# Four transformer layers of cross attention: the softmax of four heads runs two chunks ahead of the transposes

## The chip, the cores and the metric

The kernel runs as one program on all 8 cores of a Trainium2 chip, two dies of four cores. Each core computes one of the 8 batch entries by itself; nothing is exchanged. The metric is the device time of the slowest core in microseconds.

## The reference

Four layers follow each other. `x` is (8, 112, 512), the context is (8, 375, 512); all is float32.

```python
# L0 and L3: keys and values from context and x together, 16 heads of 32
q = latents @ q_w + q_b
kv = concat([context, latents]) @ kv_w + kv_b
attn = softmax(where(mask, q k^T / 32, -inf)); h = (attn @ v) @ out_w + out_b + latents
x = gelu_tanh(rmsnorm(h, w) @ mlp_w1 + b1) @ mlp_w2 + b2 + latents
# L1: two attentions with 16 heads of 128 and one extra bias key, then an MLP with exact gelu
x = x + attend(layernorm(x), context, ...)   # twice
x = x + gelu(layernorm(x) @ w_fc1 + b) @ w_fc2 + b
# L2: 16 heads of 32 over the context, with a boolean mask, then an MLP with gelu_tanh
x = x + attend(layernorm(x), context, ...)
x = x + gelu_tanh(layernorm(x) @ fc_w + b) @ proj_w + b
```

## The kernel before

**Precision.** Most products are made of three passes over a high and a low part of each operand (`mm3`, lines 542 to 546). Every weight unit is 128x2048 floats. It arrives by DMA in two halves, ScalarE writes its high part (`split`, line 728) and VectorE its low part (line 888). Queries, first MLP products, transposes and the products of probabilities and values use plain float32.

**Order.** `make_plan` writes one list of steps by hand. Each engine walks the same list and issues its own part of each step, strictly in that order; semaphores connect the engines. So where a step stands in the list sets its place in four queues at once. Queues of DMAs follow from it: `place_units` gives each weight unit one of 12 slots of SBUF, in the order of first use, and SyncE loads a unit when the last reader of its slot is done.

**The groups.** Group 0 is L0's attention, groups 1 to 8 are L1's two attentions, group 9 is L2's, group 10 is L3's. A group has four chunks (`GC`) of 128 columns. In L0, L2 and L3 a chunk holds four heads of 32, and `wide_attention` (line 109) orders its steps:
- `scores` of a chunk come in two parts of two heads, each head in one of two banks of PSUM (`S_B`). VectorE adds the mask, reduces to the minimum and writes the row to `prob` (line 934), which frees the bank. `prob` has eight rows, as many as two chunks of four heads.
- `exps` is ScalarE's exponential with its sum (line 784). `norm` is VectorE's reciprocal and multiplication (lines 942, 946).
- `turn` is the transpose of one tile of up to 128 keys for four heads on TensorE (line 619), into bank `T_B` or `Q_B` by turns, and the copy by ScalarE into `turned`. L0 and L3 have four tiles, L2 three. It waits until all four heads are normalised and until the bank's last user is copied.
- `pv` is the product with the values (line 640) for one tile. `attended` makes the high half of the result on ScalarE and the low half on VectorE (line 866).
- `out` is the product with the output weights, 3 passes of 512 columns. It waits for both halves of `attended` and for the split of its half of the output weights.

**Before the chunks** stands `first_scores`: the scores and the softmax of chunk 0. In the loop the scores of chunk c+1 stand among the transposes of chunk c, its normalisation right behind, and the transposes of c+1 follow the values' product of c. Each `out` comes one chunk late. Through `keys` and `filler`, L0's attention has keys and values of L1 between its chunks. L2 has splits of L3's value weights, L3 the split of its own output weights in chunk 0. `boundary` (line 186) orders the steps between a product's end and the next layer part; `mlp` (line 171) those of an MLP.

Lines of mm3: 544 is high by high, 545 high by low, 546 low by high; 602 is scores, 619 is turn, 640 is pv.

Of the kernel before, what the change touches and what calls it, by code (L numbers as in the profile page):

```python
# [32 lines left out]
GC = 4  # L33
# [52 lines left out]
def make_plan():  # L86
# [22 lines left out]
    def wide_attention(g, keys=(), splits=(), filler=(), between=()):  # L109


        last = len(OF[g].tiles) - 1
        for c in range(GC - 1):
            put(("turn", g, c, 0), ("turn", g, c, 1), ("scores", g, c + 1, 0))
            if c > 0:
                put(("attended", g, c - 1))
            put(*[("turn", g, c, t) for t in range(2, last + 1)])
            put(("exps", g, c + 1, 0), ("scores", g, c + 1, 1), ("exps", g, c + 1, 1), ("norm", g, c + 1, 0), ("norm", g, c + 1, 1))
            if c < len(splits):
                put(*splits[c])  # L120
            if keys:
                put(("keys", *keys[c]))
            if c > 0:
                put(("out", g, c - 1))
            put(*[("pv", g, c, t) for t in range(last + 1)])
        c = GC - 1
        put(("attended", g, c - 1), ("turn", g, c, 0), ("turn", g, c, 1), *filler)
        if keys:
            put(("keys", *keys[c]))
        put(("out", g, c - 1), ("turn", g, c, 2))  # L130
        for t in range(last + 1):
            put(("pv", g, c, t))
            if t == 0 and last == 3:
                put(("turn", g, c, 3))
        put(("attended", g, c), *between, ("out", g, c))
# [53 lines left out]

    def first_scores(g):  # L190

        if OF[g].nh == 1:
            return [("scores", g, 0), ("other queries", g), ("exps", g, 0), ("norm", g, 0)]
        return [(kind, g, 0, part) for part in (0, 1) for kind in ("scores", "exps")] + [("other queries", g), ("norm", g, 0, 0), ("norm", g, 0, 1)]
# [9 lines left out]
    first = first_scores(0)  # L204
    put(*first[:2], ("keys", 0, 2), *first[2:], ("keys", 0, 3), ("resid", 0), ("values", 0, 0), ("values", 0, 1))
    split(("k", 1))
    put(("values", 0, 2), ("values", 0, 3))
    wide_attention(0, [(1, c) for c in range(GC)], [both(("o", 0)), both(("v", 1))], [("values", 1, 0)], [("values", 1, 1)])
# [14 lines left out]
    boundary(4, [("values", 9, 1)], [("query", 9), *first_scores(9), ("values", 9, 2)])  # L223
# [911 lines left out]
```

How the kernel before makes its waits and increments, by code:

```python
        @block.sync  # L482
        def _(sp):
            for unit in UNITS:
                slot, old = HOME[unit]
                if old is not None:
                    sp.wait_ge(*slot_free(old))
                for piece, arrived in enumerate(raw_in[slot]):
                    if unit[0] == "ctx":
                        ks = slice(2 * piece, 2 * piece + 2)
# [2 lines left out]
                        continue  # L493
                    half = slice(piece * WT // 2, (piece + 1) * WT // 2)
                    sp.dma_start(raw_of(unit)[:, half], w_d[WEIGHTS.index(unit)][:, half]).then_inc(arrived, 16)
                if unit == ("k", 0):
                    sp.dma_start(mask_i[0:LQ, 0:LC].bitcast(I32), mask_int_d.broadcast_to([LQ, LC])).then_inc(mask_i_in, 16)
                    sp.dma_start(x[0:LQ, :], x_d).then_inc(x_in, 16)
                    sp.dma_start(prob[0:LQ, 7, :].bitcast(U8)[:, 0:LC], mask_bool_d.broadcast_to([LQ, LC])).then_inc(mask_b_in, 16)
                    sp.dma_start(value_rows[0:8, 0, :], value_rows_d[0]).then_inc(rows_in, 16)
                    sp.dma_start(value_rows[0:8, 1, :], value_rows_d[1]).then_inc(rows_in, 16)
            sp.wait_ge(added, len(ADDS))
            sp.dma_start(out_d, x[0:LQ, :]).then_inc(out_done, 16)
            sp.wait_ge(out_done, 16)
# [2 lines left out]
        @block.gpsimd  # L508
# [23 lines left out]
                    g = item[1]
                    pool.wait_ge(prepared, 2)
                    if g >= 2 and OF[g - 2].kind == "bias":
```

## Time and profile before

| | |
|---|---|
| median of 3 runs | 551.43 us (550.58 to 551.54) |
| profiled execution | 549.31 us |
| its span, slowest core (core 5) | 547.5 us |
| spans of the eight cores | 543.8 to 547.5 us |
| TensorE busy | 502.3 us, 92% |
| VectorE busy | 309.8 us, 57% |
| ScalarE busy | 294.4 us, 54% |
| mean granted clock of TensorE, core 5 | 0.956 |

Busy times are those of core 5. In the chain of work that ended last each step is followed back to what released it. A timeline row that carries a bracket tells how long the engine had stood still before it and who released it. Consecutive instructions of one kind are merged into one row with a count; matrix instructions overlap a little, so the next row can start before the one above ends. A granted clock of 1.00 is 2.4 GHz, 0.50 is 1.2 GHz.

### The profile page before, as it was taken

How to read it: one execution, taken by the hardware profiler on the slowest of the kernel's cores; microseconds unless marked ns; L12 is line 12 of the kernel's file. 1: busy time of each engine (PE TensorE's matmuls, PEld its weight loads, DVE VectorE, ACT ScalarE, POOL GpSimd, SP SyncE). 2: the span in 40 equal slices, each digit the busy share in tenths (PEclk: the TensorE clock that was granted, in tenths of full speed). 3: DMA queues.
4: the chain of work that ended last, by engine and by line, in shares of the span. 5: the costliest groups of instructions: out<-in, count | busy, mean ns of one | idle time of the engine just before them, and what ended most of it. 6: DMA issues, size and time to landing. Idle time of an engine off the chain costs nothing.

```text
span 547.5 us, 8826 instructions; the slowest of 8 cores (543.8 to 547.5 us)
## 1 busy us (share of the span) xinstructions
PE 502.3 (92%) x3224; PEld 427.6 (78%) x3224; DVE 309.8 (57%) x681; ACT 294.4 (54%) x634; POOL 14.5 (3%) x33
## 2 busy tenths in 40 slices
PE   3799998989989999999999999898988998988697
PEld 3577777868879899888999999787756887755595
DVE  2656823765565657744656567376455374575263
ACT  2447734664565656735565556365365464466261
POOL 0000000010000000010000000000000100000000
PEclk9989898999999999999999999999769998978799
DMA  8997037991511909380544539589920189620000
GB/s 242 280 315 237 0 127 224 255 304 49 181 51 22 280 7 269 117 248 1 148 159 133 176 103 280 172 210 332 239 82 2 43 261 299 203 75 1 2 1 18
DMA packets 24281, 84.19 MB, mean 154 GB/s; under 512 B 3088, under 2 KB 3968, under 8 KB 24240
## 3 DMA queue, kind: packets, MB, share of 16 engines
q1 hardware_dynamic: 22976, 81.17, 48.6%
q0 software_dynamic: 976, 2.08, 1.9%
q8 instruction: 28, 0.46, 0.4%
q10 hardware_dynamic: 288, 0.37, 0.2%
q14 instruction: 13, 0.11, 0.1%
HBM read 83.37 MB, written 0.23 MB: 153 GB/s over the span
## 4 chain that ended last, share of the span: by engine, by line
PE 60%; issue 26%; DVE 5%; ACT 5%; DMA 2%; SPq 1%; POOL 0%; POOLq 0%
PE bank L544 12%; PE bank L546 12%; PE bank L545 11%; PE bank L675 9%; PE bank L586 5%; PE bank L602 4%; PE bank L619 3%; PE bank L632 3%; DVE wsp L865 2%; DMA raw<-weights 2%; ACT prob L784 1%; ACT wsp L725 1%; ACT L721 1%; PE bank L640 1%; DVE prob L934 1%
## 5 line engine op out<-in xcount | busy, mean ns | idle before, releaser
L865 DVE TENSOR_TENSOR wsp<-raw,wsp 128x1024 fp32r<-128x1024 f32 x98 | 117.3, 1223 | 36.1 <-ACT wsp L725 35.9
L725 ACT ACTIVATE wsp<-raw 128x1024 fp32r<-128x1024 f32 x98 | 100.2, 1056 | 15.1 <-PE bank L546 12.7
L544 PE MATMUL bank<-ctx,wsp 128*128 128x376 f32 (+1 forms) x176 | 65.2, 370 | 2.6 <-DVE wsp L865 2.6
L675 PEld LDWEIGHTS bank<-hT,raw 128*128 128x128 f32 x512 | 63.3, 204 | 4.6 <-issue 3.7
L675 PE MATMUL bank<-hT,raw 128*128 128x112 f32 x512 | 63.7, 288 | 3.1 <-ACT hT L726 3.1
L545 PE MATMUL bank<-ctx,wsp 128*128 128x376 f32 (+1 forms) x176 | 61.5, 349 | 0.0
L546 PE MATMUL bank<-ctx,wsp 128*128 128x376 f32 (+1 forms) x176 | 61.4, 349 | 0.0
L544 PE MATMUL bank<-wsp,ctx 128*128 128x512 f32 (+3 forms) x140 | 57.6, 412 | 0.2 <-DVE wsp L865 0.2
L586 PE MATMUL bank<-hT,raw 128*128 128x112 f32 x352 | 46.8, 297 | 10.9 <-DMA hT<-x_t 8.2
L546 PE MATMUL bank<-wsp,ctx 128*128 128x512 f32 (+3 forms) x140 | 55.7, 398 | 0.0
L545 PE MATMUL bank<-wsp,ctx 128*128 128x512 f32 (+3 forms) x140 | 55.6, 397 | 0.0
L586 PEld LDWEIGHTS bank<-hT,raw 128*128 128x128 f32 x352 | 45.3, 212 | 11.8 <-issue 11.1
L602 PE MATMUL bank<-K,Q 32*112 32x488 f32 (+2 forms) x240 | 49.6, 397 | 3.3 <-DVE low L934 2.5
L725 ACT ACTIVATE V<-bank 128x512 f32<-128x512 f32 (+3 forms) x35 | 21.0, 599 | 58.8 <-PE bank L546 58.8
L619 PE MATMUL bank<-ident,prob 112*128 112x112 f32 (+3 forms) x272 | 40.2, 281 | 8.7 <-DVE prob L946 8.5
L619 PEld LDWEIGHTS bank<-ident,prob 112*128 112x128 f32 (+3 forms) x272 | 32.2, 153 | 17.0 <-issue 13.4
L602 PEld LDWEIGHTS bank<-K,Q 32*112 32x112 f32 (+1 forms) x240 | 29.2, 183 | 13.9 <-issue 6.2
L544 PEld LDWEIGHTS bank<-ctx,wsp 128*128 128x128 f32 x176 | 33.7, 192 | 6.9 <-issue 5.1
L784 ACT ACTIVATE prob<-prob,low 112x488 f32<-112x488 f32 (+1 forms) x48 | 31.7, 664 | 8.8 <-DVE low L934 8.8
L827 ACT ACTIVATE prob<-bank,vec 128x112 f32<-128x112 f32 x64 | 17.5, 361 | 33.1 <-PE bank L675 33.1
L546 PEld LDWEIGHTS bank<-ctx,wsp 128*128 128x128 f32 x176 | 34.0, 193 | 1.2
L866 DVE SCALAR_TENSOR_TENSOR K<-bank,vec,K 128x375 fp32r<-128x375 f32 (+2 forms) x44 | 27.5, 625 | 13.2 <-ACT K L726 13.2
(88 smaller groups left out, 734.6 us busy)
## 6 DMA issues: line engine op xcount, KB each, us to landing
raw<-weights SPq DMA_DIRECT2D x152, 512.0 KB, 7.7
brow<-bias_rows POOLq DMA_DIRECT2D x9, 224.0 KB, 7.6
raw<-ctx_t SPq DMA_DIRECT2D x2, 375.0 KB, 9.1
hT<-x_t ACTq DMA_DIRECT2D x1, 224.0 KB, 7.3
x<-x_rows SPq DMA_DIRECT2D x1, 224.0 KB, 13.0
out<-x SPq DMA_DIRECT2D x1, 224.0 KB, 2.4
mask_i<-mask_int SPq DMA_DIRECT2D x1, 164.1 KB, 12.3
vec<-vectors ACTq DMA_DIRECT2D x1, 138.0 KB, 8.4
```

The costliest lines, as they stand in the source:

```text
L544: pe.matmul(out, lhs(HI), rhs(HI), start=start, stop=False)
L545: pe.matmul(out, lhs(HI), rhs(LO), start=False, stop=False)
L546: return pe.matmul(out, lhs(LO), rhs(HI), start=False, stop=stop)
L586: last = pe.matmul(half_bank((T_B, Q_B), c), w[:, k, c * P:(c + 1) * P], hT[:, k, :], start=k == H_ORDER[0], stop=k == H_ORDER[-1])
L602: last = pe.matmul(S_B[S_USERS.index(user) % 2][0:LQ, 0:L.cols], Q[r, a, c * LQ:(c + 1) * LQ], K[r, slot, b, 0:L.cols], start=(a, b) == (H ...
L619: last = pe.transpose(b[0:m, n * LQ:(n + 1) * LQ], prob[0:LQ, score_row(g, SCORE[g, c] + j), t0:t0 + m], ident[0:LQ, 0:LQ])
L675: last = pe.matmul(b[:, c * LQ:(c + 1) * LQ], w[:, k, c * P:(c + 1) * P], hT[:, k, :], start=k == H_ORDER[0], stop=k == H_ORDER[-1])
L725: return act.activation(dst, src, ACT.Copy, scale=scale)
L784: act.activation(row, src, ACT.Exp, bias=low[0:LQ, n % 8:n % 8 + 1], scale=-1.0, accum_out=den[0:LQ, n % 8:n % 8 + 1]).then_inc(s_exp, 1)
L827: last = act.activation(gelu[:, u % 2, c * LQ:(c + 1) * LQ], b[:, c * LQ:(c + 1) * LQ], function, bias=vec[:, at:at + 1])
L865: return dve.tensor_tensor(dst, src, hi.bitcast(F32), ALU.subtract)
L866: return dve.scalar_tensor_tensor(dst, src, bias, hi.bitcast(F32), ALU.add, ALU.subtract)
```

## The change

`wide_attention` is written anew. Its scores are those of chunk c+2 rather than c+1; `first_scores` makes the scores and the softmax of chunks 0 and 1. In a chunk, the first two transposes are followed by `out` of the chunk before and the other transposes. Then the scores of c+2 alternate with `pv` by pairs of tiles, then come `attended`, the two normalisations of c+2 and whatever other work the caller gives for this chunk (`behind`).

The other work moves with it. In L0 the halves of the splits of L0's output weights and of L1's values stand on both sides of L1's keys, and the values 0 and 1 of L1 stand in the last two chunks. The scores of chunk 1 of L0 stand on both sides of values 0. In L2 the scores of chunk 1 stand behind values 2. In L3 the output weights are split beside keys 0 and 1 instead of in chunk 0, and both score steps of chunk 1 stand between keys 3 and values 3.

```diff
--- before.py
+++ after.py
@@ -106,33 +106,18 @@
     def split(unit, pieces=(0, 1)):
         put(*[("split", unit, i) for i in pieces])
 
-    def wide_attention(g, keys=(), splits=(), filler=(), between=()):
-
-
-        last = len(OF[g].tiles) - 1
-        for c in range(GC - 1):
-            put(("turn", g, c, 0), ("turn", g, c, 1), ("scores", g, c + 1, 0))
-            if c > 0:
-                put(("attended", g, c - 1))
-            put(*[("turn", g, c, t) for t in range(2, last + 1)])
-            put(("exps", g, c + 1, 0), ("scores", g, c + 1, 1), ("exps", g, c + 1, 1), ("norm", g, c + 1, 0), ("norm", g, c + 1, 1))
-            if c < len(splits):
-                put(*splits[c])
-            if keys:
-                put(("keys", *keys[c]))
+    def wide_attention(g, behind):
+
+        tiles = range(len(OF[g].tiles))
+        for c in range(GC):
+            put(("turn", g, c, 0), ("turn", g, c, 1))
             if c > 0:
                 put(("out", g, c - 1))
-            put(*[("pv", g, c, t) for t in range(last + 1)])
-        c = GC - 1
-        put(("attended", g, c - 1), ("turn", g, c, 0), ("turn", g, c, 1), *filler)
-        if keys:
-            put(("keys", *keys[c]))
-        put(("out", g, c - 1), ("turn", g, c, 2))
-        for t in range(last + 1):
-            put(("pv", g, c, t))
-            if t == 0 and last == 3:
-                put(("turn", g, c, 3))
-        put(("attended", g, c), *between, ("out", g, c))
+            put(*[("turn", g, c, t) for t in tiles[2:]])
+            ahead = scored(g, c + 2) if c + 2 < GC else []
+            put(*ahead[:2], ("pv", g, c, 0), ("pv", g, c, 1), *ahead[2:4])
+            put(*[("pv", g, c, t) for t in tiles[2:]], ("attended", g, c), *ahead[4:], *behind[c])
+        put(("out", g, GC - 1))
 
     def head_attention(g, unit_ahead, between=(), keys_ahead=0, values_ahead=0):
 
@@ -187,11 +172,16 @@
 
         put(("add", i), ("layernorm", i), *between, ("turn_h", i), *behind, ("resid", i + 1))
 
+    def scored(g, c):
+
+        return [(kind, g, c, part) for part in (0, 1) for kind in ("scores", "exps")] + [("norm", g, c, 0), ("norm", g, c, 1)]
+
     def first_scores(g):
 
         if OF[g].nh == 1:
             return [("scores", g, 0), ("other queries", g), ("exps", g, 0), ("norm", g, 0)]
-        return [(kind, g, 0, part) for part in (0, 1) for kind in ("scores", "exps")] + [("other queries", g), ("norm", g, 0, 0), ("norm", g, 0, 1)]
+        two = scored(g, 0) + scored(g, 1)
+        return two[:4] + [("other queries", g)] + two[4:]
 
     put(("load", ("q", 0)))
 
@@ -202,10 +192,11 @@
     put(("keys", 0, 0), ("masks",), ("keys", 0, 1))
     split(("v", 0))
     first = first_scores(0)
-    put(*first[:2], ("keys", 0, 2), *first[2:], ("keys", 0, 3), ("resid", 0), ("values", 0, 0), ("values", 0, 1))
+    put(*first[:2], ("keys", 0, 2), *first[2:7], ("keys", 0, 3), *first[7:9], ("values", 0, 0), ("resid", 0), *first[9:11], ("values", 0, 1), *first[11:])
     split(("k", 1))
     put(("values", 0, 2), ("values", 0, 3))
-    wide_attention(0, [(1, c) for c in range(GC)], [both(("o", 0)), both(("v", 1))], [("values", 1, 0)], [("values", 1, 1)])
+    wide_attention(0, [[*both(("o", 0))[:1], ("keys", 1, 0), *both(("o", 0))[1:]], [*both(("v", 1))[:1], ("keys", 1, 1), *both(("v", 1))[1:]],
+                       [("keys", 1, 2), ("values", 1, 0)], [("keys", 1, 3), ("values", 1, 1)]])
     boundary(0, [("values", 1, 2)])
     mlp(0, [("k", 2)])
     boundary(1, [("keys", 2, 0)], [*both(("v", 2)), ("query", 1), *first_scores(1), ("values", 2, 0)])
@@ -220,16 +211,16 @@
     head_attention(8, None, [("keys", 9, 3)])
     boundary(3, [("values", 9, 0)])
     mlp(1, [("o", 9)])
-    boundary(4, [("values", 9, 1)], [("query", 9), *first_scores(9), ("values", 9, 2)])
-
-    wide_attention(9, (), [[], both(("v", 10))[:1], both(("v", 10))[1:]], (), [("values", 10, 0)])
+    boundary(4, [("values", 9, 1)], [("query", 9), *first_scores(9)[:5], ("values", 9, 2), *first_scores(9)[5:]])
+
+    wide_attention(9, [[], both(("v", 10))[:1], both(("v", 10))[1:], [("values", 10, 0)]])
     boundary(5, [("values", 10, 1)], [("values", 10, 2)])
     mlp(2, [("k", 10)])
 
-    boundary(6, [], [("x_split", 1), ("query", 10), ("keys", 10, 0), ("keys", 10, 1)])
+    boundary(6, [], [("x_split", 1), ("query", 10), *both(("o", 10))[:1], ("keys", 10, 0), *both(("o", 10))[1:], ("keys", 10, 1)])
     first = first_scores(10)
-    put(*first[:2], ("keys", 10, 2), *first[2:], ("keys", 10, 3), ("values", 10, 3))
-    wide_attention(10, (), [both(("o", 10))])
+    put(*first[:2], ("keys", 10, 2), *first[2:7], ("keys", 10, 3), *first[7:11], ("values", 10, 3), *first[11:])
+    wide_attention(10, [[], [], [], []])
     boundary(7)
     mlp(3, [])
     put(("add", 8))
```

## Rows read from the trace of the kernel before

**Rows 1.** Page: TensorE's busy row, its clock by slice, the chain.

```profile
PE 502.3 (92%) x3224; PEld 427.6 (78%) x3224; DVE 309.8 (57%) x681; ACT 294.4 (54%) x634; POOL 14.5 (3%) x33
...
PEclk9989898999999999999999999999769998978799
...
PE 60%; issue 26%; DVE 5%; ACT 5%; DMA 2%; SPq 1%; POOL 0%; POOLq 0%
```

**Rows 2.** Table by stretch: length, busy PE, PEld, DVE, ACT, POOL, clock, DMA, GB/s.

```profile
396.20:402.58 6.38, 4.09 (x49) 2.83 (x48) 3.95 (x15) 4.46 (x12) 0.00 (x0) 0.95 0.60 191
402.58:410.83 8.25, 8.16 (x51) 5.60 (x52) 4.15 (x16) 5.29 (x13) 0.00 (x0) 0.50 0.00 1
...
417.90:421.65 3.75, 3.12 (x39) 2.26 (x39) 1.32 (x2) 1.59 (x4) 0.00 (x0) 1.00 0.00 0
480.56:487.88 7.32, 4.95 (x61) 3.32 (x61) 5.10 (x16) 6.41 (x15) 0.00 (x0) 0.96 0.25 96
487.88:497.73 9.85, 9.59 (x63) 6.37 (x64) 6.84 (x17) 5.93 (x14) 0.00 (x0) 0.51 0.01 2
497.73:505.05 7.32, 5.82 (x63) 3.77 (x64) 4.86 (x16) 5.17 (x14) 0.00 (x0) 1.00 0.00 1
505.05:510.88 5.83, 4.74 (x54) 3.10 (x54) 0.44 (x3) 3.87 (x7) 0.00 (x0) 1.00 0.01 3
```

**Rows 3.** Timeline of TensorE in L3: start, us, instruction, idle before, releaser.

```profile
482.30 0.98 PE L619 MATMUL bank<-ident,prob 112*120 112x112 f32 x8
...
484.57 0.98 PE L640 MATMUL bank<-turned,V 128*32 128x112 f32 x32
487.88 1.73 PE L619 MATMUL bank<-ident,prob 112*128 112x112 f32 x8 [2.34 <-DVE prob L946]
...
505.05 0.96 PE L619 MATMUL bank<-ident,prob 112*128 112x112 f32 x8 [1.46 <-DVE prob L946]
```

**Rows 4.** Timeline of ScalarE in L3: last exponential, attended rows behind it.

```profile
503.04 0.69 ACT L784 ACTIVATE prob<-prob,low 112x488 f32<-112x488 f32 x1
...
503.72 0.33 ACT L726 ACTIVATE O<-bank,vec 128x112 fp32r<-128x112 f32 x1
```

**Rows 5.** Timeline of VectorE in L3: keys 3 low half, attended low half.

```profile
480.33 0.72 DVE L866 SCALAR_TENSOR_TENSOR K<-bank,vec,K 128x488 fp32r<-128x488 f32 x1
...
504.82 0.33 DVE L866 SCALAR_TENSOR_TENSOR O<-bank,vec,O 128x112 fp32r<-128x112 f32 x1
```

**Rows 6.** Timeline of TensorE in L2.

```profile
397.77 0.67 PE L619 MATMUL bank<-ident,prob 112*119 112x112 f32 x4
...
399.64 0.79 PE L640 MATMUL bank<-turned,V 128*32 128x112 f32 x24
402.58 1.73 PE L619 MATMUL bank<-ident,prob 112*128 112x112 f32 x8 [2.16 <-DVE prob L946]
```

**Rows 7.** Timeline of TensorE in L0: preamble, first transposes, score step, end.

```profile
27.82 0.44 PE L602 MATMUL bank<-K,Q 32*112 32x488 f32 x1 [1.06 <-DVE low L934]
...
44.61 0.93 PE L619 MATMUL bank<-ident,prob 112*128 112x112 f32 x8
...
55.34 0.44 PE L602 MATMUL bank<-K,Q 32*112 32x488 f32 x1 [0.71 <-DVE low L934]
...
82.31 0.39 PE L544 MATMUL bank<-wsp,ctx 128*120 128x512 f32 x1
```

**Rows 8.** Timeline of VectorE in L0: the split of L0's output weights.

```profile
51.67 2.35 DVE L865 TENSOR_TENSOR wsp<-raw,wsp 128x1024 fp32r<-128x1024 f32 x2
```

**Rows 9.** Table by stretch, cores 0, 5, 7: L0's first scores, and L3.

```profile
26.00:36.00 10.00, 8.72 (x38) 6.17 (x37) 8.31 (x24) 4.83 (x12) 0.00 (x0) 1.00 0.99 310
490.00:492.00 2.00, 2.00 (x8) 1.15 (x8) 0.34 (x2) 1.80 (x6) 0.00 (x0) 0.50 0.00 0
...
26.00:36.00 10.00, 8.88 (x33) 6.55 (x32) 8.31 (x24) 4.18 (x10) 0.00 (x0) 0.83 0.96 278
...
490.00:492.00 2.00, 2.00 (x10) 1.71 (x12) 1.51 (x5) 0.86 (x2) 0.00 (x0) 0.50 0.00 0
```

## The prediction

> **What bounds the kernel now.** I read the page first. TensorE is busy for 92% of the span and makes 60% of the chain that ended last [rows 1], so time goes where TensorE stands still or runs at its lower clock. Three stages have heads of 32 and are touched: L0's attention (44.6 to 82.3 us), L2's (396.2 to 421.65) and L3's (480.56 to 510.88). The table by chunk of L2 (without its third) and L3 comes next [rows 2]. At full clock a chunk of four heads takes 7.32 us in L3 and 6.38 in L2, though TensorE is busy in it for only 4.1 to 5.8 us. The second chunk of each takes 9.85 and 8.25 us, nearly all busy, at a granted clock of 0.50 or 0.51, which is 1.2 GHz instead of 2.4. So there are two losses: stalls, and the low clock after them. The timeline names the stalls: in L3 the transposes wait 2.34 and 1.46 us for VectorE's normalised probabilities [rows 3], in L2 2.16 us [rows 6]. L0 has keys and values of L1 between its chunks and shows one stall of 0.71 us [rows 7].
>
> **How one chunk turns over now.** A score step handles two heads. Two score banks exist, so the second step waits until VectorE has masked and reduced both heads of the first. From the end of the first step to the end of the second it is 484.57 - 482.30 = 2.27 us in L3, whatever lies between [rows 3], and 399.64 - 397.77 = 1.87 in L2 [rows 6]. From there to the next transpose, 487.88 - 484.57 = 3.31 us pass: reduce, exponentials, two normalisations [rows 3]. In L2 it is 402.58 - 399.64 = 2.94.
>
> **Part 1, two chunks ahead: the removed wait and the one in its place.** The transposes no longer wait for normalisation, which is now a chunk old. But `attended` of a chunk stands on ScalarE behind the second pair of exponentials of the chunk two ahead, and the out product stands ahead of transposes 2 and 3 of the next chunk on TensorE. ScalarE's last exponential ends 503.73 - 501.73 = 2.0 us after the score step, its high half of the attended rows takes 0.33 and VectorE's low half 0.33 [rows 4, 5]. With the hops, out can start 2.75 us after the second score step in L3; in L2, where the matching chain is 0.37 shorter, I take 2.5. Behind the waiting out queue two transposes, the next scores and all that VectorE does with them. The new loop in L3 is out 0.70 + transposes 0.93 + score step 0.87 + 2.27 + 2.75 = 7.5 us against 7.32. So steady state gains nothing; it only occurs twice instead of three times, since the scores of chunk 1 move into the preamble.
>
> **Part 2, L3.** The preamble gets two score steps with nothing between them, right behind keys 3 (478.6 us would end the first). VectorE then is still normalising chunk 0 until 480.33 and has the low half of keys 3 after it [rows 5]; these stand ahead of the new reduction in its order. It starts at 481.0, ends at 482.2, and the second step ends 0.9 later at 483.1: 5.35 us from 477.75, of which 3.0 are standing still. Then values 3 as before. From the first transpose to out of chunk 0: transpose 2 must wait for the copy of transpose 0 (1.2), first score step ends at 3.05, second at 5.3, out at 8.05. One loop of 7.5. From out of chunk 1 to the final add, with no scores left: out 0.7, transposes 0.93, copy and PV 1.3, then chunk 3 with 0.88 + 0.7 + 0.93 + 1.0 + 0.8 + 0.8 = 5.1; together about 7.6 with what is left of hops. Sum 5.35 + 8.05 + 7.5 + 7.6 = 28.5 against 510.88 - 480.56 = 30.3 [rows 2]: **-1.8 us**, if the clock stayed full. The range is -2.9 (no cost for the backlog beyond L2's kind) to 0.
>
> **Part 3, L2.** Preamble 0.75 + 1.87 = 2.6 us; there VectorE is free. But nothing separates it from chunk 0, so ScalarE's copy of transpose 0 stands behind the exponentials of chunk 1 and transpose 2 starts 2.3 us after transpose 0. First score step 3.5, second 5.4, out 7.9. Loop 0.7 + 0.45 + 0.75 + 1.87 + 2.5 = 6.3. From out of chunk 1 to values of L3 5.6, in which the two splits of L3's value weights (1.0 us on ScalarE, 1.23 on VectorE each) stand ahead of copies and halves. Sum 2.6 + 7.9 + 6.3 + 5.6 = 22.4 against 421.65 - 396.20 = 25.45 [rows 2]: **-3.05 us** at full clock; -4 to -1.5.
>
> **Part 4, L0.** The preamble steps are covered by values 0 and cost their own 1.7 us, which leave chunk 0. There is little to remove. The new thing: out of chunk 0 comes before keys of L1 instead of behind them, and needs the first half of the output weights. VectorE did that split at 51.67, 7.06 us after the first transpose at 44.61 [rows 7, 8]. Now the score steps start 1.3 us later (the wait on transpose 0's copy), `attended` stands ahead of the normalisations and waits for ScalarE's exponentials, 1.5 us more: the normalisations end at 9.9 and the split at 11.1. TensorE reaches out at 2.17 + 0.85 + 2.2 + 0.5 + 2.2 (keys) + 0.9 = 8.8. A stall of 2.35 us. In chunk 2 the copy of transpose 0 stands behind both splits of L1's values on ScalarE, 1.3 us. Walking the order on to the end: out of chunk 0 at 11.15, of chunk 1 at 19.35, last out ends at 37.25; with 1.7 ahead 38.95 against 82.31 - 44.61 = 37.7 [rows 7]: **+1.25 us**, between -0.5 (were the split hidden) and +2.5.
>
> **Part 5, the moved split of L3's output weights.** Two halves of 1.0 us on ScalarE and 1.2 on VectorE leave chunk 0 of L3, where they followed the normalisations and delayed nobody, and go beside keys 0 and 1, 2.7 us each on TensorE. I count 0: neither engine has over 1.4 us there. Without this cover it would cost at most its 2.4 us. It takes its second slot earlier, so the last loads of MLP 3 can start some us later; they are first used over 40 us after. The same in L0: keys 3 of L1 moves back, so slots come free about 4 us later; MLP 0's fourth unit has some 20 us. 0 to +0.5.
>
> **The clock.** As the profile ran, L0 to L3 contain drops already; those are in the three stage times of before. At full clock I get -1.8 - 3.05 + 1.25 = -3.6 us. Prices of a drop: 9.85 - 7.32 = 2.5 us in a waiting chunk of L3, 1.9 in L2 [rows 2]. Where it follows: after the stalls of 2.34 and 2.16 us the clock is 0.50 [rows 2], and for the first of them on all eight cores, of which the first and the last stand in rows 9; after the 1.06 us ahead of a score step in L0 [rows 7] core 5 fell (0.83 over the stretch, one of four) and core 0 did not (1.00, one of four) [rows 9]; the stretch that ends with a stall of 1.46 us, and the one after it, stayed at 1.00 [rows 2, 3]. So after the change: L0's 2.35 us stall drops it, cost 1.7; L3's 3.0 us in the preamble drops it under values 3, at most twice 2.8 us, I take 2.0; L2 (0.5, 0.5 and 1.4 us close together) in most cores, 1.4. The later stalls of 1.3 us per chunk mostly do not. Sum 5.1. **Total -3.6 + 5.1 = +1.5 us.**
>
> The profiled execution took 549.31 us (span 547.5 and 1.8 around it), 2.1 below the median 551.43. On the median: **552.9 us.**
>
> **Rivals.** (1) The clock stays full in L2 and L3: no stall of over 2.3 us is left in L2, and L3's falls ahead of dense work. It decides if the preamble's stall in L3 stays under about 2 us or the drop passes quickly. Then only L0 pays 1.7: -1.9, or -3.6 with none: 549.5 to 547.8, take 548.7, faster. Against: the 3.0 us. (2) The many short stalls hold the clock down: two loops at low clock in L3 and L2 and a longer drop in L0, 4.0 + 2.5 + 2.5 = 9.0 instead of 5.1, so +5.4, 556.8. For: the cores that fell after 1.06 us [rows 9]; against: L3's last two chunks at 1.00 [rows 2]. The Trainium skill, TensorE: Matmul & The Clock Gate, section on psum-queue depth-cycling, says that short idle spells between groups of matmuls, repeated often, make the clock swing between its two levels; by that rule this rival is the case, and rows 2 bear it out for the second chunks only. (3) The wait only moves and gains and losses cancel: 551.4 within 1. (4) The loop through ScalarE isn't what ends last, and two chunks of lead hide everything: chunks fall to TensorE's own 5.5 us in L3; 8 us less, 543.4. Against: ScalarE runs in the order of the plan.
>
> **How the numbers follow.** Forecast 0.38, rivals 0.27, 0.12, 0.15 and 0.08. A measurement tells 0.2% (1.1 us) from no change. Faster: 0.27 + 0.08 + 0.02 of the forecast's spread = 0.37. Same: 0.15 + 0.08 of that spread = 0.23. Slower: 0.28 + 0.12 = 0.40. The range takes in the bounds of rival 1 down to 546.8 and rival 2 up to 556.8 and leaves out rival 4. The forecast's own range, 550.5 to 555, stands beside it.
>
> **What would show it.** Right: transposes of chunks 1 to 3 wait for nothing of VectorE's normalisation; out waits for the low attended half by some 1.3 us in L2 and L3, and for the weight split by over 2 us in L0; the second score step of L3's preamble waits about 3 us and VectorE's row before it is the low half of keys; chunk to chunk stays at 7.3 to 7.5 us. Wrong: a granted clock of 1.00 through L2 and L3, an out that never waits, or a difference outside the three stages.

## The result, and the profile after

| | before | after |
|---|---|---|
| median, us | 551.31 (550.58 to 551.54) | 557.79 (554.46 to 560.37, 4 runs) |
| profiled execution, us | 549.31 | 555.36 |
| spans of the eight cores in it | 543.8 to 547.5 | 546.9 to 553.6 |

The ratio is 1.0121, interval 1.0088 to 1.0153: slower by 6.5 us. The 552.9 on record had the sign right and the size not; the time lies above the range's end of 556.8.

In some executions the cores of one die ran at a lower clock and took some per cent longer; the ratios and mean spans below leave those out, the medians do not.

The slowest core's excess needs parting first. Every run lists eight spans. Over 49 runs of the kernel before that stood beside the experiments (those of the last one, with fillers in L2, not counted), the mean core took 546.1 us and the slowest 549.4. Over the four of after it was 550.7 and 555.8. So the typical core lost 4.6 us, and the distance from it to the slowest grew from 3.3 to 5.1, another 1.8.

From the page of after, TensorE's busy row, its clock by slice, and the group of the scores (busy, mean ns | idle before, releaser):

```profile
PE 507.1 (92%) x3224; PEld 431.0 (78%) x3224; DVE 310.1 (56%) x681; ACT 294.4 (53%) x634; POOL 14.5 (3%) x33
...
PEclk9989998988999999999999999899967999977699
...
L593 PE MATMUL bank<-K,Q 32*112 32x488 f32 (+2 forms) x240 | 49.9, 400 | 7.3 <-DVE low L925 7.0
```

The work is the same, 3224 instructions, but TensorE is busy 4.8 us longer than in [rows 1] (each page is that of its slowest core): products at the lower clock, not more products. Score steps (L593) stand still for 7.3 us.

Timeline of TensorE in L3 of after, core 3, the slowest (start, length, instruction; idle before it and its releaser in brackets). Lines moved up by 9: 593 is scores, 610 the transposes, 535 the first of an `out`.

```profile
480.31 0.92 PE L593 MATMUL bank<-K,Q 32*112 32x488 f32 x6
484.25 2.05 PE L593 MATMUL bank<-K,Q 32*112 32x488 f32 x6 [3.02 <-DVE low L925]
...
490.83 0.93 PE L610 MATMUL bank<-ident,prob 112*128 112x112 f32 x8
...
499.01 0.46 PE L535 MATMUL bank<-wsp,O 128*112 128x512 f32 x1 [1.32 <-DVE O L857]
...
504.66 1.75 PE L610 MATMUL bank<-ident,prob 112*128 112x112 f32 x8
506.58 0.74 PE L535 MATMUL bank<-wsp,O 128*112 128x512 f32 x1 [0.17 <-DVE O L857]
...
515.63 0.46 PE L535 MATMUL bank<-wsp,O 128*112 128x512 f32 x1 [0.94 <-DVE O L857]
```

Against [rows 3]: no transpose waits for VectorE's normalisation any more. In its place `out` waits 1.32 us for the low half of the attended rows, and the preamble's second score step 3.02 us. Products at the low clock are told by their length: 1.75 instead of 0.93 to 0.99 for the same eight transposes.

VectorE ahead of that step in the preamble, core 3 of after:

```profile
482.03 0.86 DVE L937 TENSOR_SCALAR prob<-prob,rden 112x488 f32<-112x488 f32 x2
482.80 0.72 DVE L857 SCALAR_TENSOR_TENSOR K<-bank,vec,K 128x488 fp32r<-128x488 f32 x1
483.44 0.66 DVE L925 CUSTOM_DVE_ANT_0 prob<-bank,mask_i 112x488 f32<-112x488 f32 x1
```

The normalisation of chunk 0 and the low half of keys 3 stand ahead of the reduction that frees the bank.

TensorE in L2 and L0, the same core:

```profile
57.97 0.49 PE L535 MATMUL bank<-wsp,O 128*112 128x512 f32 x1 [2.22 <-DVE wsp L856]
...
400.56 1.14 PE L593 MATMUL bank<-K,Q 32*112 32x376 f32 x6 [0.85 <-DVE low L925]
401.62 0.99 PE L610 MATMUL bank<-ident,prob 112*128 112x112 f32 x8
403.94 0.67 PE L610 MATMUL bank<-ident,prob 112*119 112x112 f32 x4 [1.32 <-ACT turned L716]
...
410.49 0.74 PE L535 MATMUL bank<-wsp,O 128*112 128x512 f32 x1 [0.18 <-DVE O L857]
```

Table by stretch of core 3 (length, TensorE busy, granted clock, DMA share, GB/s). Three of L0 (first transpose to `out` of chunk 0, on to chunk 2's third transpose, to the end), four of L2 (second scores, chunk 0 to its `out`, the loop, the rest), four of L3 likewise, and one at the start of L1, which the change does not touch:

```profile
46.81:57.97 11.16, 8.21 (x81) 1.00 0.50 177
57.97:67.99 10.02, 8.68 (x78) 1.00 0.00 0
67.99:83.98 15.99, 15.99 (x142) 1.00 0.13 36
398.93:401.62 2.69, 1.83 (x13) 1.00 0.99 404
401.62:410.49 8.87, 7.37 (x58) 0.67 0.45 161
410.49:418.86 8.37, 8.20 (x51) 0.50 0.00 0
418.86:425.76 6.90, 6.76 (x71) 0.79 0.01 2
480.31:490.83 10.52, 7.50 (x26) 0.68 0.61 199
490.83:499.01 8.18, 6.12 (x69) 1.00 0.01 2
499.01:506.58 7.57, 7.01 (x63) 0.81 0.00 1
506.58:515.63 9.05, 8.09 (x94) 0.78 0.01 2
118.00:126.00 8.00, 5.89 (x31) 0.71 0.97 275
```

In L0 the stall of 2.22 us is followed by two stretches at 1.00. Seven of the eight cores had this stall, of 2.19 to 2.22 us, and on one of them (core 6) the clock fell behind it. In L2 the clock falls behind the stall of 1.32 us and stays at 0.50 through the whole loop: 8.37 us, nearly all busy, with one wait of 0.18 us left in it. Before, one chunk of L2 ran so [rows 2].

**By stage.** Each stage ends in a residual addition on VectorE. The times between the additions, as means over the eight cores of one profiled execution each, compare kernels. Stages with the same code in several kernels tell the noise, up to 1.4 us between two of them:

| attention of | old order, us | new order, us | difference |
|---|---|---|---|
| L0 | 82.99, 82.86, 83.30, 83.49, 84.18 | 85.43, 86.13, 85.84, 85.26, 85.45 | +2.3 |
| L2 | 44.70, 44.54, 45.36, 44.49 | 44.92, 45.69, 45.40, 46.05, 45.88 | +0.8 |
| L3 | 52.16, 52.34, 51.09, 52.52 | 53.01, 54.44, 53.07, 53.80 | +1.6 |

Means are compared in the last column. Their sum before rounding, +4.6, agrees with what the mean core lost over all runs. The first entry of a cell is before or after; the others are the experiments below, but for the last one, that leave the stage as it is.

The clock does not make this difference. In the three stages together TensorE stood at 0.50 for 30.3 us in the profiled execution of before and for 29.9 in that of after, as means over the cores: less in L0 (4.3 instead of 6.0) and L3 (8.1 instead of 12.4), more in L2 (17.5 instead of 12.0).

### The profile page after: what moved, and what is told of

Its sections match the earlier page's. It is cut to its first block, busy times and chain, and to the rows that moved or that the text cites. A ratio compares the mean times of both kernels' runs of the same rounds, so it can differ in the third digit from the quotient of the medians.

```text
span 553.6 us, 8826 instructions; the slowest of 8 cores (546.9 to 553.6 us)
## 1 busy us (share of the span) xinstructions
PE 507.1 (92%) x3224; PEld 431.0 (78%) x3224; DVE 310.1 (56%) x681; ACT 294.4 (53%) x634; POOL 14.5 (3%) x33
## 4 chain that ended last, share of the span: by engine, by line
PE 59%; issue 26%; DVE 6%; ACT 6%; DMA 2%; POOL 0%; SPq 0%; POOLq 0%
PE bank L535 12%; PE bank L537 11%; PE bank L536 11%; PE bank L666 9%; PE bank L577 6%; PE bank L593 4%; PE bank L610 3%; PE bank L623 2%; DMA raw<-weights 2%; DVE wsp L856 2%; DVE prob L925 2%; ACT prob L775 1%; ACT wsp L716 1%; PE bank L631 1%; ACT L712 1%
## 5 line engine op out<-in xcount | busy, mean ns | idle before, releaser
L666 PEld LDWEIGHTS bank<-hT,raw 128*128 128x128 f32 x512 | 65.1, 209 | 4.6 <-issue 3.6
L666 PE MATMUL bank<-hT,raw 128*128 128x112 f32 x512 | 65.5, 293 | 3.0 <-ACT hT L717 3.0
L535 PE MATMUL bank<-ctx,wsp 128*128 128x376 f32 (+1 forms) x176 | 64.8, 368 | 1.4 <-DVE wsp L856 1.4
L536 PE MATMUL bank<-ctx,wsp 128*128 128x376 f32 (+1 forms) x176 | 60.8, 346 | 0.0
L537 PE MATMUL bank<-ctx,wsp 128*128 128x376 f32 (+1 forms) x176 | 60.6, 345 | 0.0
L577 PE MATMUL bank<-hT,raw 128*128 128x112 f32 x352 | 47.9, 301 | 10.9 <-DMA hT<-x_t 8.2
L593 PE MATMUL bank<-K,Q 32*112 32x488 f32 (+2 forms) x240 | 49.9, 400 | 7.3 <-DVE low L925 7.0
L577 PEld LDWEIGHTS bank<-hT,raw 128*128 128x128 f32 x352 | 46.4, 216 | 11.8 <-issue 11.1
L593 PEld LDWEIGHTS bank<-K,Q 32*112 32x112 f32 (+1 forms) x240 | 29.7, 184 | 18.9 <-issue 12.2
L610 PEld LDWEIGHTS bank<-ident,prob 112*128 112x128 f32 (+3 forms) x272 | 33.4, 156 | 10.7 <-ACT turned L716 4.5
L535 PEld LDWEIGHTS bank<-ctx,wsp 128*128 128x128 f32 x176 | 33.5, 190 | 5.3 <-issue 3.4
L537 PEld LDWEIGHTS bank<-ctx,wsp 128*128 128x128 f32 x176 | 33.6, 191 | 1.2
L536 PEld LDWEIGHTS bank<-ctx,wsp 128*128 128x128 f32 x176 | 33.6, 191 | 0.9
```

Of the source, the lines that this page charges most:

```text
L535: pe.matmul(out, lhs(HI), rhs(HI), start=start, stop=False)
L536: pe.matmul(out, lhs(HI), rhs(LO), start=False, stop=False)
L537: return pe.matmul(out, lhs(LO), rhs(HI), start=False, stop=stop)
L577: last = pe.matmul(half_bank((T_B, Q_B), c), w[:, k, c * P:(c + 1) * P], hT[:, k, :], start=k == H_ORDER[0], stop=k == H_ORDER[-1])
L593: last = pe.matmul(S_B[S_USERS.index(user) % 2][0:LQ, 0:L.cols], Q[r, a, c * LQ:(c + 1) * LQ], K[r, slot, b, 0:L.cols], start=(a, b) == (H ...
L610: last = pe.transpose(b[0:m, n * LQ:(n + 1) * LQ], prob[0:LQ, score_row(g, SCORE[g, c] + j), t0:t0 + m], ident[0:LQ, 0:LQ])
```

## The experiments

All ratios are to the kernel before on the same chip. The four batches of experiments ran on four different chips, so two experiments of different batches are compared by their ratios.

**Which stage.** Three kernels keep the new order in one group and the old one in the others:

```diff
-    wide_attention(9, [[], both(("v", 10))[:1], both(("v", 10))[1:], [("values", 10, 0)]])
+    near_attention(9, (), [[], both(("v", 10))[:1], both(("v", 10))[1:]], (), [("values", 10, 0)])
```

`near_attention` is the old `wide_attention`, called with the old preamble. A fourth kernel is before with the split of L3's output weights beside keys 0 and 1 alone.

New order in L0 alone:

> The new order in L0's attention alone (its preamble, the loop, the places of its splits, keys and values); L2, L3 and their preambles as before. My theory, that each of the three stages pays for itself and the rest is TensorE's clock: L0's part, from the start to the addition behind its attention, grows by 2 to 3 us in the mean of the cores, with a stall of about 2.2 us of out of chunk 0 on the split of the output weights; the median is +2 to +4 us over before. Rival, that the time lost in parts that the change doesn't touch (the first cross attention and the MLP of L1, about 2 us in the profile of after) comes from the shifted order of weight units in L0: then it is here in full, +4 to +6 us, and in neither of the other two kernels.

In L2 alone:

> The new order in L2's attention alone. My theory: L2's chunks are some 3 us shorter at full clock, but the stalls of 0.9 and 1.3 us ahead of its first chunk drop the clock to 0.50 and it stays there through chunks 0 and 1, longer than the 10 us of before; the part from the addition ahead of L2 to the one behind it is within 1 us of before, and the median within 1.5 us. Rival, that the clock only lies this low because the stages before it ran later: then it stays as short as before here and the kernel is 2 to 3 us faster.

In L3 alone, with its split:

> The new order in L3 alone, with the output weights split beside keys 0 and 1. My theory: the second score step of chunk 1 waits 3.0 us behind VectorE's normalisations and the low half of keys 3; L3's part is 0.5 to 1.5 us longer, the median +0.5 to +2. Rival, that a larger part of the loss is here, since the clock falls again after the loop's waits: +3 to +5 us.

The split alone:

> The kernel before with one edit: L3's output weights are split beside keys 0 and 1 instead of in chunk 0 of its attention. My theory: nothing, within 0.5 us, as ScalarE and VectorE have room there and had it in chunk 0. Rival: the splits delay the high or low half of keys 0 and with it the first scores, up to +2.4 us; or they gave up room in chunk 0, up to -1 us.

Measured: L0 1.0068 (1.0047 to 1.0088), L2 0.9997 (0.9983 to 1.0010), L3 1.0041 (1.0022 to 1.0060), the split 1.0003 (0.9982 to 1.0024). So the split is free, L0 costs 3.7 us, L3 2.3, and L2, which had the largest gain in the forecast, gives none. The three add up to 1.06% of the 1.21%. L3 came out above the +0.5 to +2 expected of it: its stage took 54.4 us against 52.2. L0 and L2 lie where they were expected.

**The stalls, one by one.** Put the products of chunk c all between its two score steps, so that `attended` stands ahead of the second pair of exponentials:

```diff
-            put(*ahead[:2], ("pv", g, c, 0), ("pv", g, c, 1), *ahead[2:4])
-            put(*[("pv", g, c, t) for t in tiles[2:]], ("attended", g, c), *ahead[4:], *behind[c])
+            put(*ahead[:2], *[("pv", g, c, t) for t in tiles], ("attended", g, c), *ahead[2:], *behind[c])
```

> The changed kernel with one thing moved in the loop of all three groups: between the first and the second score step stand all products with the values and attended, so that ScalarE makes the attended rows ahead of the second pair of exponentials instead of behind it. My theory, that the loop that ends last runs through ScalarE's queue to out: the waits of out of 1.3 us in L3 and the like in L2 go, a chunk with scores falls from 7.5 to about 6 us in L3, the attention of L3 and L2 shorten by 3 us each, out of chunk 0 in L0 waits 1 us less or so; the median is 4 to 7 us below the changed kernel's 557.8. Rival, that the loop ends with the two score banks or with the normalisations: within 1.5 us of it.

Measured 1.0042 (1.0023 to 1.0060), so 4 us better than after, at the lower end of what was expected. But L3's attention took 53.7 us and L2's 45.1, as in after, and not 3 us less each; L0's took 84.55. TensorE on core 3, L3:

```profile
488.29 1.03 PE L609 MATMUL bank<-ident,prob 112*120 112x112 f32 x8 [0.35 <-ACT turned L715]
495.58 1.03 PE L609 MATMUL bank<-ident,prob 112*120 112x112 f32 x8 [1.51 <-ACT turned L715]
502.85 1.03 PE L609 MATMUL bank<-ident,prob 112*120 112x112 f32 x8 [1.51 <-ACT turned L715]
```

The wait of `out` is gone, and in the loop 1.51 us stand one step later, for ScalarE's copy of the first transposes, which is queued behind the same exponentials. The loop is 502.85 - 495.58 = 7.27 us instead of 7.57. ScalarE's order holds the loop either way.

Cover for the preamble of L3, values 3 between the two score steps:

```diff
-    put(*first[:2], ("keys", 10, 2), *first[2:7], ("keys", 10, 3), *first[7:11], ("values", 10, 3), *first[11:])
+    put(*first[:2], ("keys", 10, 2), *first[2:7], ("keys", 10, 3), *first[7:9], ("values", 10, 3), *first[9:])
```

> The changed kernel with values 3 of L3 between the two score steps of chunk 1 instead of behind both. My theory, that VectorE's backlog (normalisations, low half of keys 3) makes the second step wait 3.0 us with nothing on TensorE: the wait falls under 0.5 us, L3's part is 2 to 3 us shorter and the clock drop moves or goes; the median is 2 to 3 us below the changed kernel. Rival, that the wait only moves: the first transpose's copy then stands behind the exponentials of chunk 1 on ScalarE and gives 1 to 2 us back, net under 1.5 us.

Measured 1.0123 (1.0100 to 1.0146), no better than after and not the 2 to 3 us expected, though the 3.02 us are gone and L3's attention fell from 53.0 to 51.3. The mean core was at 549.25 us (after 550.7) and the slowest at 556.0 (555.8): the typical core gained, the slowest did not. A wait of 1.57 us came in at the third transpose, for the copy of the first.

`out` of L0's chunk 0 behind the products of chunk 1 instead of ahead of them:

```diff
-            if c > 0:
+            if c > 0 and (g, c) != (0, 1):
                 put(("out", g, c - 1))
...
+            if (g, c) == (0, 1):
+                put(("out", 0, 0))
```

> The changed kernel with out of L0's chunk 0 behind the values' products of chunk 1 instead of among its transposes. My theory: its wait of 2.2 us for VectorE's split of the output weights goes; what comes instead is 0.35 us for the copy of a transpose; L0's part is 1.5 to 2 us shorter, the median 1 to 3 us below the changed kernel. Rival, that VectorE is what ends last there: the scores' reductions wait behind the same split and the second score step takes the time over, net under 0.5 us.

Measured 1.0089 (1.0059 to 1.0119): 1.8 us better than after by the middle value, but the two intervals overlap. The 2.22 us at `out` are gone; the transpose that now stands in its place waits 1.37 us for ScalarE's copy, and the stage takes 84.95 us instead of 85.26 to 86.13.

All three repairs together, values 2 placed in L2 as values 3 in L3, and the first two transposes of chunk 0 ahead of the last preamble step in both:

> Two chunks ahead with all three repairs and one more: attended ahead of the second score step, out of L0's chunk 0 late, values 3 of L3 and values 2 of L2 between the score steps of chunk 1, and in L2 and L3 the first two transposes of chunk 0 ahead of the second of them, so that their copies don't stand behind its exponentials. My theory, from the steps at full clock: L3's attention 7 to 8 us, L2's 4 to 5, L0's about 1 shorter than in the kernel before; the median is 538 to 544. Rival, that the engines' own work or a clock that stays low is the bound: 547 to 551.

Measured 1.0044 (1.0025 to 1.0063), a median of 553.3 us: the expected gain did not come, it is the value of the first repair alone. L3's attention fell to 49.8 us, but L0's took 86.5 and L2's 46.2. The waits moved again. TensorE in L0, core 0:

```profile
58.74 1.02 PE L616 MATMUL bank<-ident,prob 112*120 112x112 f32 x8 [2.59 <-ACT turned L722]
```

ScalarE ahead of it, the same core:

```profile
57.21 1.05 ACT L722 ACTIVATE wsp<-raw 128x1024 fp32r<-128x1024 f32 x1
58.16 0.96 ACT L722 ACTIVATE turned<-bank 128x448 f32<-128x448 f32 x2
```

The copy of the transposes stands behind a weight split in ScalarE's queue.

**The clock.** Before, with products that nobody reads (their bank is overwritten later) behind the products of chunk 0 in L2 (11 of 376 columns) and in L3 (9 of 488), where the transposes wait for the normalisation:

```diff
             put(*[("pv", g, c, t) for t in range(last + 1)])
+            if g > 0 and c == 0:
+                put(("fill", g, 11 if g == 9 else 9, 0))
...
+                for n in range(count):
+                    pe.matmul(b[:, 0:w], ctx[:, HI, 0, 0:P], ctx[:, HI, n % KC, 0:w], start=True, stop=True)
```

> The kernel before with matmuls that compute nothing that is used: 11 of 376 columns in L2 and 9 of 488 in L3, behind the values' product of chunk 0, where TensorE stood still for 2.16 and 2.34 us; they write a free bank. My theory, that the low clock of the chunk behind the wait follows from the wait itself: the clock stays at 1.00, chunk 1 takes 7.3 us in L3 instead of 9.9 and 6.4 in L2 instead of 8.3, the parts of L2 and L3 are 2 to 3 us shorter each, the median 3 to 5 us lower. Rival, that the clock falls from the load of the whole stretch or that the waits of chunk 1 just become visible: within 1 us of before.

Measured 0.9928 (0.9901 to 0.9955): 4 us faster by work that is thrown away. Core 3, first and second chunk of L2, then of L3:

```profile
396.62:403.04 6.42, 6.19 (x59) 1.00 0.55 169
403.04:409.45 6.41, 4.99 (x52) 1.00 0.00 1
479.14:486.47 7.33, 7.14 (x70) 1.00 0.27 95
486.47:493.98 7.51, 5.86 (x64) 1.00 0.01 2
```

The second chunks take 6.41 and 7.51 us instead of 8.25 and 9.85 [rows 2], and the first ones 6.42 and 7.33 instead of 6.38 and 7.32.

After, with 11 such products of 488 columns between the score steps of L3's chunk 1:

> The changed kernel with 11 matmuls of 488 columns that compute nothing between the two score steps of chunk 1 in L3, where TensorE stood still for 3.0 us. My theory: the wait as such stays (VectorE's backlog), the clock doesn't fall under values 3; L3's part is 1.0 to 2.0 us shorter than in the changed kernel. Rival, that the drop costs nothing there because the next waits absorb it: within 0.5 us.

Measured 1.0061 (1.0033 to 1.0088), 3 us better than after; L3's attention took 51.7 us instead of 53.0 to 54.4.

After, with 4 products in L2's preamble and 6 behind the first two transposes of chunks 0 to 2 of L2:

> The whole change, with matrix products of 376 columns that nobody reads put where TensorE stands still in L2: 4 between the two score steps of chunk 1, and 6 behind the first two transposes of chunks 0, 1 and 2. Question: did the low clock take L2's gain? In the changed kernel the attention of L2, from the residual addition before it to the one after it, takes 44.9 us as a mean over the cores, against 44.7 before, and TensorE's clock is granted at 0.50 for 17.1 us of it on most cores, from the wait of 1.32 us on. Theory (the order gains 3.0 us in L2 at full clock and the low clock takes it back): the clock stays at 1.00 through chunks 0 and 1, the loop is 6.3 to 6.6 us instead of 8.37, and the stage is 41.7 to 42.7; the time falls by 2 to 3 us against the changed kernel, ratio to before 1.006 to 1.008. Rival (the order itself gains nothing in L2, its waits are only moved): the clock may be full but the stage stays at 44 to 45.5 us, ratio 1.010 or above. Second rival (fillers this short don't hold the clock): 0.50 is still granted and the stage is 45 to 46.

Measured 1.0066 (1.0030 to 1.0101), 3 us better than after. TensorE on core 3:

```profile
403.79 0.67 PE L612 MATMUL bank<-ident,prob 112*119 112x112 f32 x4 [0.28 <-ACT turned L728]
...
409.54 0.46 PE L537 MATMUL bank<-wsp,O 128*112 128x512 f32 x1 [0.22 <-DVE O L869]
```

Its table by stretch, from the first transpose by way of two `out` to the values of L3:

```profile
401.49:409.54 8.05, 7.34 (x69) 1.00 0.69 263
409.54:415.96 6.42, 5.98 (x57) 1.00 0.01 3
415.96:422.07 6.11, 5.86 (x70) 1.00 0.00 0
```

The same order at full clock takes 8.05 + 6.42 + 6.11 = 20.58 us where after took 8.87 + 8.37 + 6.90 = 24.14: the low clock cost core 3 3.6 us. The stage is 43.5 us as a mean, 2.1 less than the new order without fillers (45.6) and 1.3 less than the old without them (44.8). The expected 41.7 to 42.7 was missed by 0.8, in part since on four of the eight cores the clock fell ahead of the chunks too, inside the stage.

**The orders at the same clock.** The old order with fillers of its own took 43.2 us in L2, no more than the new one's 43.5. So the 1.3 us are the fillers' gain and not the order's, and a fair comparison of the orders needs cores whose clock did the same in both. Each pair below has the old order first and runs from the stage's first score step to its residual addition: L0 (before, core 4; L2 with fillers, core 3), L2 (both with fillers, core 0 each, the clock at 0.50 for 3.4 us ahead of the chunks), L3 (both with fillers, cores 0 and 5). Other cores with such a clock agree with these within 0.1 us; of the new order in L3 there is this one alone.

```profile
27.58:85.28 57.70, 54.56 (x398) 1.00 0.52 164
22.94:83.44 60.50, 54.77 (x398) 1.00 0.49 153
390.20:423.97 33.77, 29.33 (x241) 0.95 0.27 89
392.65:427.36 34.71, 31.83 (x252) 0.95 0.27 85
467.34:505.46 38.12, 33.72 (x298) 1.00 0.19 65
467.33:507.03 39.70, 34.48 (x300) 1.00 0.16 56
```

At the same clock the new order is longer in every stage: by 2.8 us in L0, 0.9 in L2 and 1.6 in L3. That is 5.3 us, which is the loss of the mean core and a little more. Most of it lies ahead of the chunks. In L3 the stretch from the first score step to the first transpose takes 15.6 us instead of 10.1, and the chunks give back 3.9 (24.1 instead of 28.0); in L0 it takes 23.1 instead of 21.1, and the chunks take 0.8 more. The fillers of L2 stand in other places in the two orders, and what they cost there themselves is not parted from the 0.9.

**A loop that does not wait for ScalarE.** Two chunks ahead in L2 and L3 only, L0 as before. The cut below is against after; `late` starts with the second score step of chunk 1. The second score step of chunk c+2 goes among the transposes of c+1, `attended` of c right behind its products, and values 3 of L3 cover the preamble:

```diff
         for c in range(GC):
-            put(("turn", g, c, 0), ("turn", g, c, 1))
+            put(("turn", g, c, 0), ("turn", g, c, 1), *late[:2])
             if c > 0:
                 put(("out", g, c - 1))
-            put(*[("turn", g, c, t) for t in tiles[2:]])
+            put(*[("turn", g, c, t) for t in tiles[2:]], *late[2:])
             ahead = scored(g, c + 2) if c + 2 < GC else []
-            put(*ahead[:2], ("pv", g, c, 0), ("pv", g, c, 1), *ahead[2:4])
-            put(*[("pv", g, c, t) for t in tiles[2:]], ("attended", g, c), *ahead[4:], *behind[c])
+            late = ahead[2:]
+            put(*ahead[:2], *[("pv", g, c, t) for t in tiles], ("attended", g, c), *behind[c])
```

> Two chunks ahead in L2 and L3 alone, L0 as in the kernel before. The second score step of chunk c+2 stands among the transposes of chunk c+1, attended of chunk c ahead of it, and values 3 of L3 cover its normalisation. So out waits neither for the exponentials nor do the copies of the transposes stand behind both pairs. My theory, that only the places in ScalarE's queue made the loop 7.3 to 7.5 us and the engines' work would allow 5.3 to 5.8: L3's part 7 to 9 us shorter than before, L2's 5 to 8, the median 536 to 541. Rival, that the normalisations on VectorE or a low clock bind next: 545 to 549.

Measured 0.9801 (0.9774 to 0.9827), from three runs of 539.7 to 540.9 us: 11 us faster than before and some 17 than after. TensorE in L3, core 1 of the profiled execution:

```profile
473.03 1.03 PE L644 MATMUL bank<-ident,prob 112*120 112x112 f32 x8 [0.76 <-ACT turned L750]
...
478.72 0.46 PE L569 MATMUL bank<-wsp,O 128*112 128x512 f32 x1 [0.72 <-DVE O L891]
...
484.61 0.46 PE L569 MATMUL bank<-wsp,O 128*112 128x512 f32 x1 [0.69 <-DVE O L891]
```

Its table by stretch: chunk 0 to its `out`, the loop, and on to the `out` of chunks 2 and 3:

```profile
470.48:478.72 8.24, 6.72 (x75) 1.00 0.44 168
478.72:484.61 5.89, 5.20 (x64) 1.00 0.00 1
484.61:488.81 4.20, 3.93 (x52) 1.00 0.00 0
488.81:492.52 3.71, 2.77 (x44) 1.00 0.02 4
```

On this core no stall of the chunks in L3 reaches 0.8 us until the last `out`, the clock stays full, and the loop takes 5.89 us against 7.57. L3's attention is 44.8 us as a mean instead of 52.2, L2's 41.9 instead of 44.7. Two chunks of lead are worth about 10 us, if the chain of the removed wait is not handed to ScalarE. Part of that is the clock's: in L3, from the first score step to the addition, this kernel took 34.1 us, the old order at full clock 38.1 and before, with its drop, 40.4 to 40.6. So the order gives 4.0 us there and the missing drop 2.4.

## Why the prediction was right and wrong

**The walk through the queues was right up to the last chunks.** Stalls, predicted and then measured: `out` of L0's chunk 0 for the weight split 2.35 and 2.22 us; L3's preamble 3.0 and 3.02, behind the low half of keys 3 as said; `out` in the loops of L3 1.3 and 1.32. From L0's first transpose to its last `out` 37.25 and 83.98 - 46.81 = 37.17. L3's loop 7.5 and 7.57, L2's at full clock 6.3 and 6.42. Two chunks ahead gains nothing in the steady state, as part 1 says. The split of part 5 cost nothing (1.0003). In L2 `out` waited 0.18 us and not some 1.3, as the products ahead of it ran at 0.50. The preamble of L0 cost 2.0 us (23.1 instead of 21.1) and not 1.7, so its order +1.5 us and not +1.25.

**Parts 2 and 3: the ends of the stages were under-sized.** The sum for L3 took 7.6 us from `out` of chunk 1 to the final addition, "together about 7.6 with what is left of hops". Its own terms, 0.7 + 0.93 + 1.3 + 5.1, add up to 8.0. Core 0 of after ran it at full clock: its `out` starts at

```profile
507.03 0.46 PE L535 MATMUL bank<-wsp,O 128*112 128x512 f32 x1 [1.32 <-DVE O L857]
```

and VectorE's addition at

```profile
515.41 0.69 DVE L960 TENSOR_TENSOR prob<-bank,xb 112x512 f32<-112x512 f32 x1 [1.11 <-PE bank L537]
```

which is 8.38. From first transpose to `out` of chunk 0 it was 8.2 instead of 8.05. So at full clock L3 is 5.35 + 8.2 + 7.57 + 8.4 = 29.5, a gain of 0.8 and not 1.8. L2 with fillers is 2.6 + 8.05 + 6.42 + 6.11 = 23.2 against 22.4: 2.3 and not 3.05. The two ends came out 0.5 and 0.8 us longer than the sums had them, and half of the 0.8 is the addition. That the rest is hops between engines which nothing overlaps where one chunk is left is likely and was not parted.

**The clock term had the wrong stages.** The forecast's sum of 5.1 us was 1.7 in L0, 1.4 in L2 and 2.0 in L3. What a core of after took above the same order at full clock is the clock's. In L0 ("L0's 2.35 us stall drops it, cost 1.7") the stall came and the drop did not: from the first transpose to the addition seven cores took 37.4 us and core 6 38.7, 0.2 as a mean. In L2 the cores of after took 36.3 us as a mean from the first score step to the addition against 33.2 on the two cores with fillers whose clock stayed full: 3.1. In L3 it is 42.4 against 39.7: 2.7. Together 6.0 us.

L2 is the miss. The wait that began the drop was foreseen ("0.5, 0.5 and 1.4 us close together"); its length was not. 1.4 us is the price of one short drop, and the clock was at 0.50 for 17.1 us on six of the eight cores, through a loop with almost no wait in it. "The later stalls of 1.3 us per chunk mostly do not" held: six of the eight cores of after had both waits of 1.32 or 1.33 us in L3's loop with the clock at 1.00, and on cores 1 and 3 it fell some 5 us behind the first. What failed is to tell from a stall's length if the clock falls: behind 2.16 and 2.34 us [rows 2, 3, 6] it did, behind 2.19 to 2.22 us in L0 it did on one core of seven.

**The gain "at full clock" was none of the order's.** The -1.8 and -3.05 us are new sums at full clock against stretches of before that hold its drops, as the prediction says itself. With its own prices of a drop, 2.5 and 1.9 us, taken off, before has 27.8 us in L3 and 23.5 in L2, against 28.5 and 22.4: a loss of 0.7 and a gain of 1.1. For the total this makes no difference, as long as the new order's drops are priced in full. But it hides that the order had next to nothing to give, and at the same clock it lost in all three stages (2.8, 0.9 and 1.6 us).

**The mean core was priced, the slowest is the metric.** Every term was read on one core. The slowest moved by 1.8 us more than the mean, and the forecast put that step at nothing, without a reason. In the stretch of L1 at 118 us, which has the same order in both kernels, the granted clock fell in four of eight cores of after (0.71 on core 3 above) and in one of before; that attention takes up to 2.6 us longer where it does. But with the split alone, at no loss of time, it fell in five. So which cores fall there differs from one execution to the next without the order there having changed. The MLP of L1 went with it: 1.6 us longer where its clock fell, on six cores of after and on one of before. If a fall is a draw of each core, the slowest core collects the draws. That the wider spread has this cause was not isolated; four runs of after are few, and it stays open.

The books by term:

| | predicted | measured |
|---|---|---|
| L0, order | +1.25 | +1.5 |
| L2, order | -3.05 | -2.3 |
| L3, order | -1.8 | -0.8 |
| clock in L0 | +1.7 | +0.2 |
| clock in L2 | +1.4 | +3.1 |
| clock in L3 | +2.0 | +2.7 |
| sum of these | +1.5 | +4.4 |
| mean core | +1.5 | +4.6 |
| slowest less mean | 0 | +1.8 |
| slowest core | +1.5 | +6.4 |

"Order" is the new order's walk at full clock less the stretch of before as it ran, drops included, and "clock" all that the lower clock cost after. 0.2 us of the mean core are in none of the rows.

**The rivals.** The second, 556.8 by short stalls that hold the clock down, came closest in time, and L2 is where it is seen. But it wanted 9.0 us of the clock and after had 6.0: it also expected two low loops in L3, where six of the eight cores had none, and a longer drop in L0. The slowest core's 1.8 us made up for that, so its nearness is luck in part. By the rule of the Trainium skill that stood behind it (TensorE: Matmul & The Clock Gate, section on psum-queue depth-cycling) the clock swings between its levels under frequent short idle spells; here it fell after such a spell, as the rule has it, but then stayed at the lower level through 8.37 us of L2 that were 98% busy. The first rival, a full clock in L2 and L3, was not the case; with it the walks above give 1.5 - 2.3 - 0.8 = -1.6 us against a before that keeps its own drops. The fourth, that two chunks of lead hide everything, was refuted for this order by the 1.32 us at `out` in L3, and comes near in the last experiment, where the loop of L3 takes 5.89 us.

## What to carry to other kernels

Where all engines walk one list, a wait that is taken from one engine comes back on the next whose queue holds the same chain. Follow the freed step's inputs through every queue until one is found in which nothing long stands ahead of it; here that took the second score step from between the values to among the next transposes, and with L0 left as it was turned +6.5 us into -11. Compare two orders at the same clock before you call a difference the order's or the clock's. Price a stall of 1 us or more on TensorE twice, as its length and as a chance of a drop that makes a busy chunk 2 to 2.5 us longer, and price it for the slowest core. Idle time there is a place for filler products: 11 of them bought 1.5 us in L2 and 9 bought 2.5 in L3.

## What the runs showed that was not expected

- A stall of 2.19 to 2.22 us in L0 left the clock at 1.00 on six of the seven cores that had it, while in L2 a stall of 1.31 to 1.33 us, with shorter ones ahead of it, was followed by a drop on all six cores that had it.
- A drop of the clock can outlast its cause: in L2 of after it held through 8.37 us of which 8.20 were busy, until about 422 us on core 3.
- Products whose result is thrown away made the kernel before 4 us faster (0.9928, 0.9901 to 0.9955), with the first chunks about as long as before (6.42 and 7.33 us against 6.38 and 7.32).
- Repairs that shorten the mean core need not shorten the slowest: values 3 in L3's preamble took 1.5 us from the mean core and nothing from the slowest.
